# Bias and clamp of the convolution: VectorE reads PSUM block by block, in place of ScalarE's four reads and one VectorE clamp in SBUF

### Which function is being tuned?

```python
xin, z = jnp.split(x @ ip, 2, axis=-1)
conv = lax.conv_general_dilated(swapaxes(xin, 1, 2), cw[:, None, :], (1,), [(DCONV - 1, 0)],
                                feature_group_count=DI)
xc = jax.nn.silu(swapaxes(conv, 1, 2) + cb)          # bias, then silu
dbl = xc @ xp
dt, Bm, Cm = dbl[..., :DTR], dbl[..., DTR:DTR + DS], dbl[..., DTR + DS:]
delta = jax.nn.softplus(dt @ dw + db)
y = _selective_scan(xc, delta, Bm, Cm, A, dpar)      # h = exp(d*A)*h + d*x*B ; y = sum(h*C) + x*D
return y * jax.nn.silu(z) @ op
# 8 sequences of 768 tokens, DM 256, DI 512, DS 16 states, DCONV 4, NL 2 layers
```

### What does the change do?

ScalarE no longer reads the convolution. VectorE reads each block out of PSUM in one instruction that adds the bias and takes the maximum with -44, at the end of steps 11 to 14 (after its four scans of the step). The clamp at the end of step 15 is gone, and so is its semaphore: ScalarE's first exp of silu, and TensorE's next use of a bank, wait for VectorE's reads.

```diff
-ACT_CONV = {11: 0, 12: 1, 13: 2, 14: 3}
-DVE_GATE, DVE_CLAMP_Z, DVE_OUT, DVE_CENTRE, DVE_CLAMP_X = 1, 2, {3: 0, 4: 1}, 6, 15
+DVE_GATE, DVE_CLAMP_Z, DVE_OUT, DVE_CENTRE = 1, 2, {3: 0, 4: 1}, 6
+DVE_CONV = {11: 0, 12: 1, 13: 2, 14: 3}
...
         @block.scalar
-                if s in ACT_CONV:
-                    m = ACT_CONV[s]
-                    if m == 0:
-                        act.wait_ge(weights_loaded.sem, weights_loaded.at(ch.stage, 16 * NW))
-                        act.wait_ge(y_added.sem, y_added.at(g - 2, SKIPPED))
-                    act.wait_ge(conv_made.sem, conv_made.at(g, m + 1))
-                    nc.scalar.activation(xc[:, half, m, :], CONV[m], ACT.Identity,
-                                         bias=conv_bias[:, back, m:m + 1]).then_inc(conv_read.sem, 1)
...
-                            act.wait_ge(x_clamped.sem, x_clamped.at(g, 1))
+                            act.wait_ge(conv_read.sem, conv_read.at(g, MC))
...
         @block.vector
-            def clamp_x(ch):
-                dve.wait_ge(conv_read.sem, conv_read.at(ch.g, MC))
-                nc.vector.tensor_scalar(xc[:, ch.half], xc[:, ch.half], LOW, None, ALU.max).then_inc(x_clamped.sem, 1)
+            def read_conv(ch, m):
+                if m == 0:
+                    dve.wait_ge(weights_loaded.sem, weights_loaded.at(ch.stage, 16 * NW))
+                    dve.wait_ge(y_added.sem, y_added.at(ch.g - 2, SKIPPED))
+                dve.wait_ge(conv_made.sem, conv_made.at(ch.g, m + 1))
+                nc.vector.tensor_scalar(xc[:, ch.half, m, :], CONV[m], conv_bias[:, ch.back, m:m + 1], LOW,
+                                        ALU.add, ALU.max).then_inc(conv_read.sem, 1)
...
-                    if s == DVE_CLAMP_X:
-                        clamp_x(nn)
+                    if s in DVE_CONV:
+                        read_conv(nn, DVE_CONV[s])
```

More of the change, by code:

```diff
@@ L245, in mamba @@
         conv_read = sem("conv_read", MC)
-        x_clamped = sem("x_clamped", 1)
         x_sig = sem("x_sig", 3)
@@ L953, in start @@
             def start(c0, c1):
-                clamp_x(c0)
-                clamp_x(c1)
+                for ch in (c0, c1):
+                    for m in range(MC):
+                        read_conv(ch, m)
             def round_(cur, nxt, nn, prv):
```

### What did one profiled run look like?

How to read it: one execution, slowest core, us unless ns; L and a number is a source line. 1 busy time by engine, 2 the same in 40 slices (tenths; PEclk the granted TensorE clock), 3 DMA queues, 4 the chain that set the end, 5 groups by cost and what they waited for, 6 DMA issues and landing times. The chain is left out here.

```text
span 14293.9 us, 147681 instructions
## 1 busy us (share of the span) xinstructions
PE 12783.8 (89%) x33062; PEld 6167.4 (43%) x33062; DVE 12052.3 (84%) x12050; ACT 8428.6 (59%) x14846; POOL 10188.5 (71%) x3260
## 2 busy tenths in 40 slices
PE   7888888889999999988888888899999999977788
PEld 3444444444444444434444444444444444434566
DVE  6999999998889888889999999989899888864322
ACT  5666666666666666656666666666666666631222
POOL 6888888788788777778888887887888777730000
PEclk9999999999999999999999999999999999987899
DMA  1111111111111111111111111111111111100000
GB/s 54 38 39 39 44 42 42 39 41 42 38 37 38 45 39 38 38 41 42 39 39 39 45 41 40 41 44 38 37 38 40 44 38 38 40 19 0 16 7 7
DMA packets 406982, 522.88 MB, mean 37 GB/s; under 512 B 85408, under 2 KB 387392, under 8 KB 406224
## 3 DMA queue, kind: packets, MB, share of 16 engines
q1 hardware_dynamic: 406224, 515.88, 12.2%
HBM read 468.51 MB, written 47.21 MB: 36 GB/s over the span
## 5 line engine op out<-in xcount | busy, mean ns | idle before, releaser
L540 POOL TENSOR_TENSOR dbx<-du,b_wide 128x1536 f32<-128x1536 f32 x2048 | 7093.6, 3473 | 1135.9 <-DVE hs L969 1134.3
L881 ACT ACTIVATE a_bank<-delta,decay 128x384 f32<-128x384 f32 x8192 | 4630.4, 581 | 3614.7 <-DVE hs L969 3492.9
L575 PE MATMUL y_bank<-hc,ident 128*128 128x512 f32 x12288 | 6050.5, 631 | 1.7 <-DVE hc L925 1.7
L925 DVE TENSOR_TENSOR hc<-hs,c_bank 128x1536 f32<-128x1536 f32 x2048 | 3561.6, 1739 | 830.5 <-PE c_bank L566 825.4
L969 DVE TENSOR_TENSOR_SCAN hs<-a_bank,carry,dbx 128x384 f32<-128x384 f32 x4096 | 3850.5, 996 | 95.4 <-ACT a_bank L881 58.3
L969 DVE TENSOR_TENSOR_SCAN hs<-a_bank,dbx 128x384 f32<-128x384 f32 x4096 | 3602.7, 936 | 102.0 <-POOL dbx L540 56.2
L575 PEld LDWEIGHTS y_bank<-hc,ident 128*128 128x128 f32 x12288 | 2433.9, 203 | 2627.5 <-issue 2623.3
L594 PE MATMUL prep_bank<-X,w_in 128*128 (+1 forms) x4144 | 2124.2, 656 | 86.8 <-ACT xin L748 48.3
L626 PE MATMUL prep_bank<-xin,tap_diag 128*128 128x384 f32 x4160 | 1427.0, 485 | 0.0
L566 PE MATMUL c_bank<-bc_parts,pick 112*128 112x384 bf16 x2048 | 709.3, 346 | 772.9 <-DVE hc L925 770.0
L594 PEld LDWEIGHTS prep_bank<-X,w_in 128*128 128x128 f32 x4144 | 805.1, 197 | 1261.0 <-issue 933.1
(11 more groups left out here) (163 smaller groups left out, 10406.8 us busy)
## 6 DMA issues: line engine op xcount, KB each, us to landing
b_wide<-b_scratch SPq DMA_DIRECT2D x2052, 192.0 KB, 2.9
fwd_scratch<-fo SPq DMA_DIRECT2D x64, 384.0 KB, 3.5
fwd_in<-fwd_scratch SPq DMA_DIRECT2D x64, 384.0 KB, 3.3
res_scratch<-fo SPq DMA_DIRECT2D x32, 384.0 KB, 3.0
res_in<-res_scratch SPq DMA_DIRECT2D x32, 384.0 KB, 4.1
w_in<-in_L_conv_in_proj SPq DMA_DIRECT2D x9, 1024.0 KB, 5.6
raw_tokens<-in_x SPq DMA_DIRECT2D x48, 128.0 KB, 2.1
out_tokens<-acc SPq DMA_DIRECT2D x16, 384.0 KB, 2.5
```

Of the source, the lines that this page charges most:

```text
L540: nc.gpsimd.tensor_tensor(dbx_buffer(cur, s), du[:, cur.half], wide(b_wide[:, s % SLOTS, :]), ALU.mult).then_inc(dbx_ready.sem, 1)
L575: last = nc.tensor.matmul(y_bank[:, c:c + 512], ident[:, :], flat[:, c:c + 512], start=(s == 0), stop=(s == DS - 1))
L881: nc.scalar.activation(a_bank[n % 2][:, 0:HALF], delta[:, cur.half, c, :], ACT.Exp, scale=decay[:, cur.back, c, s:s + 1]).then_inc(a_ready ...
L925: nc.vector.tensor_tensor(hc[:, s % 2], hs[:, s % 2], wide(c_bank[:, 0:HALF]), ALU.mult).then_inc(cmul_done.sem, 1)
```

### How fast was the old version?

| what | value |
|---|---|
| time, median of 3 runs | 14293.19 us (14292.77 to 14293.67) |
| the profiled execution | 14296.02 us, span 14293.9 us |
| TensorE busy | 12783.8 us (89%) |
| VectorE busy | 12052.3 us (84%) |
| GpSimd busy | 10188.5 us (71%) |
| ScalarE busy | 8428.6 us (59%) |
| ScalarE's reads of the convolution (L761) | 520, median 581 ns |
| VectorE's clamp of xc (L915) | 130, min/median/max 928/934/7395 ns, 299.4 us in all |
| that clamp's time in the windows 0 to 3200, 3200 to 6400, 6400 to 9600, 9600 to 12700 us | 115.61, 35.39, 113.94, 34.47 us |

### Did it help?

Change in run time: +0.4%.

The changed kernel took 14351.62 us (median of 6 runs, 14347.16 to 14355.0) against 14293.43 us (6 runs): a ratio of 1.004, 95% interval 1.0027 to 1.0053. It is 58 us slower; the prediction was 35 us faster.

What follows compares the result with a forecast made beforehand. VectorE and TensorE were taken to set the pace together, through c_bank and hc, with ScalarE slack. Clamp -160, second halves of stages 0 and 1 +42, stages 2 and 3 +83: -35 us, 14258 us, range 14175 to 14350.

Steps and rivals of the forecast that it cites:

- The clamp is slow because GpSimd holds it up, and its removal gives 160 us, 5 us in each of 32 rounds: First halves of stages 0 and 1: clamp waits out GpSimd's dbx run; removal gives about 5 us x 32 = 160 us.
- A read from PSUM is not held up: VectorE's new convolution reads: expected not to be held up by GpSimd as the clamp was; no size of its own.
- A read costs VectorE 0.45 us: VectorE, four reads a round: some 0.45 us each, from a like read's 0.53 us with its overlap taken off.
- GpSimd's wait swallows part of the reads in stages 0 and 1: Stages 0 and 1: a 1.41 us wait for GpSimd takes up part of the four reads' time.
- Stages 0 and 1: TensorE slips 2.5 us, of which 1.3 us reach the round's end in second halves, +42 us: Second z block, step 14: late fourth read delays TensorE 2.5 us; 1.3 us reach round's end, 32 second halves, +42 us.
- Stages 2 and 3: slips of 0.9 us in first and 1.7 us in second halves, which reach the round's end at their own length, +83 us: Stages 2 and 3, where TensorE bounds: estimated slips of 0.9 and 1.7 us, 32 x 2.6 = +83 us.
- the way to the other side: TensorE's waits cost 2.5 us everywhere and slow its clock, or GpSimd holds up PSUM reads: 14390 us; chance of slower 0.27.
- The fourth read is late by its place and by the three reads before it: Step 14: fourth read moves from early to the end, behind three reads, ending near 6683.3; z's second block began at 6680.8.

### Why was the prediction wrong?

The change made the kernel 58 us slower. **The main cause is one read: VectorE reads the fourth block of the convolution at the end of step 14 of a round's 16, after its four scans, and TensorE waits for that PSUM bank to project the second block of z.** With only that read moved to after the first scan of the step, the changed kernel took 14144.09 us, not 14351.62: the place costs 207 us, and without it the change would have been 150 us faster than before.

- *The clamp is slow because GpSimd holds it up, and its removal gives 160 us, 5 us in each of 32 rounds.* Right in kind. With the clamp alone left out the kernel before took 14084.72 us, 210 us less. In the changed kernel, with its reads, the rounds that had the stalled clamp got 4.17 us shorter, 129 us in all. The working had a slip: its excess of 178 us over 32 rounds is 5.6 us and not 5.4, and only 167 us of it lay in the 33 long clamps of these rounds, 5.06 us each. Not all of that comes back, as VectorE now waits there, 1.76 us on average, for ScalarE's first decay of the next round or for a dbx tile.
- *A read from PSUM is not held up.* Right: no read took over 618 ns.
- *A read costs VectorE 0.45 us.* It was 0.51 us. Four early reads on VectorE, against the kernel without the clamp and with all reads on ScalarE, cost 59 us.
- *GpSimd's wait swallows part of the reads in stages 0 and 1.* Right: VectorE's wait ahead of the first scan of step 15 fell from 1.41 to 0.41 us in first halves.
- *Stages 0 and 1: TensorE slips 2.5 us, of which 1.3 us reach the round's end in second halves, +42 us.* The wait was 2.76 us there, and second halves grew by 1.80 us, 58 us in 32.
- *Stages 2 and 3: slips of 0.9 us in first and 1.7 us in second halves, which reach the round's end at their own length, +83 us.* This is the step that failed, in first halves. The rounds grew by 2.27 and 1.96 us, 135 us in 64. TensorE's waits for the read were no longer than thought, 0.62 and 1.61 us. In second halves the round grew by about its wait. In first halves it grew by over three times the wait: against the kernel with the fourth read early, TensorE was idle 0.66 us longer and busy 1.83 us longer with the same matmuls, 2.9 us more of them at 1.2 GHz. In one such round the matmuls behind the wait, up to the next projection, took 3.90 us and not 2.76. The prediction had given the slower clock no term in its sum; it named it only as part of the way to the other side.
- *The fourth read is late by its place and by the three reads before it.* Right in stages 2 and 3. ScalarE's fourth read, put after VectorE's last scan of step 14 in the kernel before, cost only 16 us. With the clamp left out and only the fourth read on VectorE, at that late place, the kernel took 14153.81 us, and TensorE's waits for it in stages 2 and 3 of the first layer fell from 30.1 to 2.5 us. The place uses up the slack, and the 0.26 us that each of three earlier reads puts VectorE behind TensorE goes past it.

From -35 us forecast to +51 us between the two profiled spans, stages 2 and 3 account for 52 us (44 of them in first halves), the rounds with the stalled clamp for 31 us, the second halves of stages 0 and 1 for 16 us, and start and end for -12 us.

Three differences between kernels make up the whole by construction: -210.2 us for the clamp, +59.4 us for the reads on VectorE with the fourth early, +207.5 us for the fourth late. Of the last, which is 198 us between the two profiled spans, 145 us lie in stages 2 and 3 (80 us in first and 65 us in second halves). That the lower clock makes most of the first halves' part is read from the traces; no run held the clock fixed. In four of those 32 first halves the clock did not fall behind the wait, and they lost 0.9 to 1.5 us where the others lost 2.7. Not settled is what sets the loss of 2.00 us in the second halves of stages 0 and 1. One late VectorE read alone costs 69 us against the kernel without clamp or VectorE reads, more than four early ones; how much of that is the place and how much its 0.5 us of work was not separated.

### What carries over to other kernels?

When an eviction moves to another engine, ask first who waits for the bank it frees, and put it in the new engine's program order ahead of that moment; how long it takes comes second. A late read on the path of a busy TensorE costs its wait and can cost a slower clock behind it: here a wait of 0.62 us made a round 2.3 us longer. Not every wait costs anything: where TensorE would have waited for something else right after, the new wait only took its place. And a VectorE SBUF-to-SBUF instruction whose longest time is several times its median should be set against GpSimd's timeline before anything is tuned around it.

### What did the runs show of the hardware that was not expected?

- After a wait of only 0.62 us in a stream that was busy throughout, TensorE's granted clock averaged 0.85 from 2 to 12 us behind it, and an identical matmul took 0.50 us in place of 0.34. At 5051.71, 12 us after the wait, it was back at 0.34 us. It was so in 28 of 32 waits of this length at this place in the round; in the other four that matmul took 0.34 us. In stage 0, behind a wait of 1.92 us for the same read, it took 0.33 us.
- A clamp of 0.93 us waited through the boundary between two GpSimd instructions and did not get in between them: it began at 6688.00, while GpSimd's four tiles of about 3.4 us ran from 6679.22 to 6692.8 without a gap, and ended at 6693.6.
- Where the clamp began about 0.23 us ahead of the GpSimd instruction, it took its 0.93 us and GpSimd's took 4.02 us in place of 3.45 (92 cases).
- VectorE's add and max from PSUM, 128x384 float32, takes 0.60 us and lets the next instruction start after 0.51 us.
